# Preparing the keys of a second attention from the turned context that the first one left on chip

## What was changed

The first attention now keeps its turned context in the room of kT (pairs 6 and 7, each chunk as two stretches of 256 columns; the last chunk in pair 5), where the later stages find it, and its other large tiles move into the same tensor. project_keys neither loads nor turns the context. The work on one chunk's keys and values stands in a class Keys; projections, copies of K and copies of V are signalled by halves of a chunk (two tiles, one PSUM bank). Chunk 0 is projected and split during the last experts, chunk 1 projected at their end. The key turnings of the first step no longer come behind the queries of the second half of the tokens: those are projected within step 0. The splits of the other queries on GpSimd are spread over chunks 2 to 11 instead of 3 to 7. Products use two pairs of banks in turn. The room for the experts' weights (w_room) starts at pair 0 of kT instead of pair 4. The diff, cut to its core (blank lines left out):

```diff
...
+def turned_context(g, c, tile=None, rows=P):
+    if c == NCH:
+        room = g["kT"][:, 5, (NCH - 1) * BANK:(NCH - 1) * BANK + 2 * CR].bitcast(F32)
+        return room if tile is None else room[:, tile * P:tile * P + rows]
+    room = g["kT"][:, PAIRS - 2:PAIRS, c * BANK:(c + 1) * BANK].bitcast(F32)
+    return room if tile is None else room[:, tile // 2, tile % 2 * P:tile % 2 * P + rows]
...
-        kT = sb("a0_kT", [P, NK])
-        ms = sb("a0_ms", [P, MS, NK])
+        ms = g["kT"][:, 0:4, :].rearrange("p s n -> p (s n)").bitcast(F32).rearrange("p (m n) -> p m n", m=MS)
+        small = g["kT"][:, 4:6, :].bitcast(F32)
         pr = sb("a0_pr", [P, MS, NK])
         early_room = sb("a0_room", [P, HalfNorm.ROOM + Route.ROOM])
-        pT = sb("a0_pT", [P, TB, BANK])
+        pT = small[:, 1, 0:TB * BANK].rearrange("p (b n) -> p b n", b=TB)
...
-        xn = sb("a0_xn", [P, ST, D])
-        xnT = sb("a0_xnT", [P, S])
-        qT = sb("a0_qT", [P, S])
+        xn = small[:, 0, 0:S].rearrange("p (t d) -> p t d", d=D)
+        xnT = small[:, 0, S:2 * S]
+        qT = small[:, 0, 2 * S:3 * S]
...
+        def like_keys(c, bank):
+            return bank.rearrange("p (i n) -> p i n", i=2) if c < NCH else bank[:, 0:CR]
...
-                n = chunk_width(c)
-                pe.matmul(ps[SB + c % SB][:, 0:n], q_tile[:, 0, :], kT[:, c * BANK:c * BANK + n],
-                          start=True, stop=True).then_inc(scores_ready, 1)
+                pe.matmul(like_keys(c, ps[SB + c % SB]), q_tile[:, 0, :], turned_context(g, c), start=True,
+                          stop=True).then_inc(scores_ready, 1)
...
-                n = chunk_width(c)
                 act.wait_ge(chunk_turned, c + 1)
-                nc.scalar.activation(kT[:, c * BANK:c * BANK + n], ps[c % KB][:, 0:n], ACT.Copy).then_inc(k_kept, 1)
+                nc.scalar.activation(turned_context(g, c), like_keys(c, ps[c % KB]), ACT.Copy).then_inc(k_kept, 1)
...
+class Keys:
+    TILES = BANK // P
+    SIGNALS = ("kv_ready", "k_kept", "v_kept", "split_done")
+    def __init__(self, nc, g, signals):
+        self.nc, self.g = nc, g
+        self.left = g["on"][:, :, :, :].rearrange("p (s j) h d -> p s (j h) d", s=2)
+        self.kf, self.kn, self.vn, self.wT = g["k_nat"], g["k_parts"], g["vn"], g["wTq"]
+        self.bias = g["prefetched"].bias
+        self.kv_ready, self.k_kept, self.v_kept, self.split_done = signals
+    def tiles_of(self, c):
+        return [P] * self.TILES if c < NCH else [P] * (KT - self.TILES * NCH - 1) + [KR]
+    def put_rows(self, c):
+        n = len(self.tiles_of(c))
+        return [(0, n, P)] if n == self.TILES else [(0, n - 1, P), (n - 1, 1, KR)]
+    def half_rows(self, c, i):
+        return (2 * i, 2, P) if i == 0 or c < NCH else (2, 1, KR)
+    def constants(self, link):
+        for kn in self.kn:
+            link(self.nc.gpsimd.memset(kn[:, :, ONES_ROW:ONES_ROW + HD], 0.0))
+            link(self.nc.gpsimd.memset(kn[:, :, ONES_ROW:ONES_ROW + PARTS], 1.0))
+            link(self.nc.gpsimd.memset(kn[:, :, K_ROWS - HD:K_ROWS], 0.0))
+    def project(self, pe, c, j, bank):
+        tiles = self.tiles_of(c)
+        if j >= len(tiles):
+            return
+        if j % 2 == 0:
+            wait(pe, self.k_kept, 2 * (c - 1) + j // 2 + 1)
+            wait(pe, self.v_kept, 2 * (c - 1) + j // 2 + 1)
+        rows = tiles[j]
+        mm = pe.matmul(bank[0:rows, (j % 2) * 2 * D:(j % 2 + 1) * 2 * D], turned_context(self.g, c, j, rows),
+                       self.wT[:, 1:3, :], start=True, stop=True)
+        if j in (1, len(tiles) - 1):
+            mm.then_inc(self.kv_ready, 1)
+    def keep_k(self, dve, c, i, bank):
+        dve.wait_ge(self.kv_ready, 2 * c + i + 1)
+        if i == 0:
+            wait(dve, self.split_done, c - 1)
+        first, n, rows = self.half_rows(c, i)
+        kv = bank.rearrange("p (j w d) -> p j w d", w=2, d=D)
+        dst = self.kf[0:rows, c % 2, first * HEADS:(first + n) * HEADS, :].rearrange("p (j h) d -> p j (h d)", h=HEADS)
+        self.nc.vector.tensor_tensor(dst, kv[0:rows, 0:n, 0, :], self.bias[0:rows, 1:2, :].to_broadcast([rows, n, D]),
+                                     ALU.add).then_inc(self.k_kept, 1)
+    def keep_v(self, act, c, i, bank):
+        act.wait_ge(self.k_kept, 2 * c + i + 1)
+        first, n, rows = self.half_rows(c, i)
+        kv = bank.rearrange("p (j w h d) -> p j w h d", w=2, h=HEADS, d=HD)
+        self.nc.scalar.activation(self.vn[0:rows, c * self.TILES + first:c * self.TILES + first + n, :, 0:HD],
+                                  kv[0:rows, 0:n, 1, :, :], ACT.Copy).then_inc(self.v_kept, 1)
+    def split(self, pool, link, c):
+        nc, slot = self.nc, c % 2
+        pool.wait_ge(self.k_kept, 2 * c + 2)
+        def parts(eng_op):
+            for first, n, rows in self.put_rows(c):
+                hs = slice(first * HEADS, (first + n) * HEADS)
+                ins = eng_op(self.kf[0:rows, slot, hs, :], self.left[0:rows, slot, hs, :],
+                             lambda blk: self.kn[slot][0:rows, hs, blk * HD:(blk + 1) * HD])
+            return ins
+        for blk in K_FIRST:
+            last = parts(lambda k, rest, to: nc.gpsimd.tensor_copy(to(blk), k))
+            link.add(last)
+        link.sync()
+        link(parts(lambda k, rest, to: nc.gpsimd.tensor_tensor(rest, k, to(K_FIRST[0]), ALU.subtract)))
+        link(parts(lambda k, rest, to: nc.gpsimd.tensor_copy(to(K_SECOND), rest)))
+        parts(lambda k, rest, to: nc.gpsimd.tensor_tensor(to(K_THIRD), rest, to(K_SECOND), ALU.subtract)
+              ).then_inc(self.split_done, 1)
...
-            for c in range(2):
-                ahead.load_chunk(sp, a, c, c)
...
+            link = Link(pool, pool_step)
             route.clear()
             pool.wait_ge(norm.xn_ready, HT * (norm.no + 1))
+            keys.constants(link)
             ahead.constants(nc, g)
             pool.wait_ge(ahead.small_in, ahead.SMALL)
             nc.gpsimd.tensor_scalar(ahead.bias[:, 0, :], ahead.bias[:, 0, :], SCALE_1, 0.0, ALU.mult, ALU.add
                                     ).then_inc(bias_scaled, 1)
+            keys.split(pool, link, 0)
...
+                if n == 29:
+                    pe.wait_ge(queries.kept, queries.no + 1)
+                    for j in range(0, 2):
+                        keys.project(pe, 0, j, ps[7])
+                if n == 30:
+                    for j in range(2, Keys.TILES):
+                        keys.project(pe, 0, j, ps[0])
                 if n == 32:
                     pe.wait_ge(q_split, 1)
-                    turn_first_queries(pe, qn, identb, ps[0], qa_turned)
+                    pe.wait_ge(keys.v_kept, 1)
+                    turn_first_queries(pe, qn, identb, ps[7], qa_turned)
...
-            turn_result(1, ps[7])
+            for j in range(0, 2):
+                keys.project(pe, 1, j, ps[2])
+            pe.wait_ge(keys.v_kept, 2)
+            turn_result(1, ps[0])
+            for j in range(2, Keys.TILES):
+                keys.project(pe, 1, j, ps[3])
...
+                if n == 31:
+                    keys.keep_v(act, 0, 0, ps[7])
+                if n == 32:
+                    keys.keep_v(act, 0, 1, ps[0])
                 if n == STEPS - 1:
                     act.wait_ge(qa_turned, 1)
-                    nc.scalar.activation(padded(qa, 1), turned(ps[0], 1), ACT.Copy).then_inc(qa_kept, 1)
+                    nc.scalar.activation(padded(qa, 1), turned(ps[7], 1), ACT.Copy).then_inc(qa_kept, 1)
...
+                if n in (30, 31):
+                    keys.keep_k(dve, 0, n - 30, ps[7] if n == 30 else ps[0])
                 if n == STEPS - 1:
                     dve.wait_ge(qa_turned, 1)
-                    nc.vector.tensor_copy(padded(qa, 0), turned(ps[0], 0)).then_inc(qa_kept, 1)
+                    nc.vector.tensor_copy(padded(qa, 0), turned(ps[7], 0)).then_inc(qa_kept, 1)
...
+        SPREAD = range(2, CHUNKS - 1)
...
+            for c in range(1, CHUNKS):
                 wait(pool, keys_turned, GROUPS * (c - 1))
...
-            for c in range(CHUNKS):
-                split_keys(c)
-                if c == 3:
+                keys.split(pool, link, c)
+                if c == SPREAD.start:
                     pool.wait_ge(queries.kept, queries.no + 1)
-                if 3 <= c < 3 + len(OTHERS):
-                    for part in range(PARTS):
-                        split_query_part(nc.gpsimd, link, g, *OTHERS[c - 3], part)
+                if c in SPREAD:
+                    done = [len(OTHERS) * PARTS * (c - SPREAD.start + i) // len(SPREAD) for i in range(2)]
+                    for i in range(*done):
+                        split_query_part(nc.gpsimd, link, g, *OTHERS[i // PARTS], i % PARTS)
             nc.gpsimd.memset(vn[:, :, :, HD:HD + 1], 1.0)
...
-            def turn_chunk(c):
-                pe.wait_ge(chunk_in[c % 2], 16 * (c // 2 + 1 + (c == NCH)))
-                wait(pe, chunkT_kept, c - 1)
```

(162 more changed lines are left out.)

55 lines of the change are left out of this document (removed).

## What the kernel has to compute

```python
# layer 0: single-head attention, keys and values are the context itself
x = x + attn0(layernorm(x), ctx, ctx, mask)         # mask is 1024 x 6404
# layer 0: top 8 of 16 routed experts and a shared one, silu(x Wg) * (x Wu) Wd
x = x + experts(layernorm(x))
# layer 1: 16 heads of 8
qh = (layernorm(x) @ Wq.T + bq)                     # 1024 x 128
kh = (ctx @ Wk.T + bk)                              # 6404 x 128
vh = (ctx @ Wv.T + bv)
attn = softmax(einsum('bhqd,bhkd->bhqk', qh, kh) * 8 ** -0.5)
x = x + einsum('bhqk,bhkd->bhqd', attn, vh) @ Wo.T + bo
# layer 1: path choice by argmax, and a last layernorm
x = layernorm(x + collapsed) * gamma + beta
```

## The kernel as it stood

| what | value |
|---|---|
| median of 3 runs | 1465.74 us (1463.66 to 1471.94) |
| the profiled execution, its own time | 1464.62 us |
| its span | 1462.9 us |
| TensorE matmuls, busy | 1405.0 us (96%) |
| VectorE, busy | 1193.0 us (82%) |
| ScalarE, busy | 1080.7 us (74%) |
| GpSimd, busy | 103.2 us (7%) |
| mean granted TensorE clock | 0.989 of full speed |

### One profiled run, no edit

One profiled execution on the slowest core, in us unless ns is written; L12 is line 12 of the kernel. 1 busy time (PEld: TensorE's weight loads), 2 busy tenths in 40 slices (PEclk: granted clock), 3 DMA queues, 4 the chain that ended last, 5 costly groups with the idle time before them and its releaser, 6 DMA issues. The chain is left out here.

```text
span 1462.9 us, 32943 instructions
## 1 busy us (share of the span) xinstructions
PE 1405.0 (96%) x13801; PEld 588.6 (40%) x13801; DVE 1193.0 (82%) x1600; ACT 1080.7 (74%) x1898; POOL 103.2 (7%) x230
## 2 busy tenths in 40 slices
PE   8999999999888899999999999999999999999987
PEld 4778779444444223222222232222222322222244
DVE  5666675456568999999999999999999999999016
ACT  3231122422566799999999999999999999999972
POOL 0000000000684000000000000000000000000010
PEclk9999999999999799999999999999999999999998
DMA  8524200200110000000000000000000000000000
GB/s 274 199 91 162 109 1 1 83 28 0 45 35 3 17 2 2 2 2 2 2 2 2 1 2 2 2 1 2 2 2 1 2 2 2 2 2 2 2 2 15
DMA packets 30518, 40.35 MB, mean 28 GB/s; under 512 B 4705, under 2 KB 28066, under 8 KB 29602
## 3 DMA queue, kind: packets, MB, share of 16 engines
q1 hardware_dynamic: 30370, 38.25, 7.6%
HBM read 37.72 MB, written 0.52 MB: 26 GB/s over the span
## 5 line engine op out<-in xcount | busy, mean ns | idle before, releaser
L1798 ACT ACTIVATE probs<-banks 128x512 f32<-128x512 f32 (+1 forms) x1632 | 876.4, 633 | 30.7 <-PE banks L1698 25.2
L1840 DVE TENSOR_REDUCE x_cmax<-banks 128x2 f32<-128x986 f32 x780 | 859.6, 1176 | 11.8 <-PE banks L1713 10.1
L1731 PE MATMUL banks<-probs,v_nat 128*9 128x256 f32 x6464 | 511.4, 383 | 2.9 <-ACT probs L1798 0.9
L1698 PE MATMUL banks<-x_qb,kT 64*128 64x512 bf16 (+1 forms) x1632 | 324.1, 379 | 3.6 <-ACT probs L1798 3.6
L1713 PE MATMUL banks<-kT,x_qa 64*128 64x493 bf16 x1560 | 300.6, 382 | 6.2 <-DVE x_cmax L1840 5.5
L1713 PEld LDWEIGHTS banks<-kT,x_qa 64*128 64x128 bf16 x1560 | 75.1, 93 | 338.8 <-DVE x_cmax L1840 263.2
L1698 PEld LDWEIGHTS banks<-x_qb,kT 64*128 64x128 bf16 (+1 forms) x1632 | 144.1, 94 | 99.8 <-ACT probs L1798 45.2
L1731 PEld LDWEIGHTS banks<-probs,v_nat 128*9 128x9 f32 x6464 | 96.9, 88 | 206.9 <-issue 179.6
L758 ACT ACTIVATE a_pr<-a_ms,a_nmax 128x6404 f32<-128x6404 f32 x8 | 45.1, 5640 | 134.6 <-DVE a_nmax L628 134.6
L530 PE MATMUL banks<-a_pT,a_ctx 128*128 128x128 f32 (+1 forms) x816 | 109.8, 278 | 3.5 <-DVE a_pT L686 3.5
L686 DVE COPY a_pT<-banks 128x512 f32<-128x512 f32 (+1 forms) x104 | 69.0, 670 | 53.9 <-PE banks L489 53.8
(11 more groups left out here) (281 smaller groups left out, 878.9 us busy)
## 6 DMA issues: line engine op xcount, KB each, us to landing
a_ms<-in_fside_1xSxS_dram SPq DMA_DIRECT2D x6, 3202.0 KB, 10.4
a_ms<-in_fside_1xSxS_dram SPq DMA_DIRECT2D x12, 512.0 KB, 5.0
a_ctx<-in_ctx_dram SPq DMA_DIRECT2D x12, 256.0 KB, 5.5
p_chunk<-in_ctx_dram SPq DMA_DIRECT2D x12, 256.0 KB, 3.0
m_w<-in_L_ffn_w_gate_dram SPq DMA_DIRECT2D x15, 64.0 KB, 1.7
m_w<-in_L_ffn_w_up_dram SPq DMA_DIRECT2D x15, 64.0 KB, 2.1
m_w<-in_L_ffn_w_down_dram SPq DMA_DIRECT2D x15, 64.0 KB, 2.0
out_dram<-f_z SPq DMA_DIRECT2D x2, 256.0 KB, 2.3
```

Of the source, the lines that this page charges most:

```text
L1698: pe.matmul(bank[0:rows, :], kT[half, pair_of(u), kt * P:kt * P + rows], qb[half, u % 2, :], start=True, stop=True).then_inc(ring_ready, 1)
L1731: mm = pe.matmul(ps[ACC][at:at + HD + 1, first:first + n], vn[0:rows, kt, 2 * pair_of(u) + h, :], probs[0:rows, (u * KT + kt) % PB, h, fir ...
L1798: nc.scalar.activation(probs[0:rows, tile % PB, h, :], bank_of(item)[0:rows, :], ACT.Exp).then_inc(ring_done, 1)
L1840: nc.vector.tensor_reduce(cmax[:, u % 2, job // PIECES, job % PIECES, :], big[:, M_BANK + 2 * (n % 2):M_BANK + 2 * (n % 2) + 2, 0:PN], AX_ ...
```

## Timing with the edit

The kernel now needs 1.3% less time.

The changed kernel takes 1446.9 us (median of 4 runs, 1446.61 to 1447.11) against 1465.76 us before: the ratio is 0.9874, with a 95% interval of 0.9855 to 0.9892. Its profiled execution took 1446.94 us and has a span of 1445.2 us, so the two spans differ by 17.7 us.

A forecast was written before the change was run, and what follows sets the result against it. TensorE was taken to set the pace in key preparation, held back once a step. Steps -13, stage start -5.5 and chunk 0 in the experts +1.5 sum to -17, so 1449 us, range 1443 to 1457.

The forecast's parts named there:

- The step of 6.5 us: Key preparation: a step of one chunk falls from 8.09 us to four plain pairs of 1.63 us, 6.5 us.
- The start: Start of key preparation: second product some 5.5 us sooner; chunk 0's projection in the experts costs 1, perhaps 1.5 us.
- No change in the first attention: First attention: its scores read the same data in two stretches, with no change in time.
- that GpSimd keeps up: Key preparation: GpSimd, about 4.2 us of splitting with query splits spread, stays under 6.5 us a step.
- The forecast's -13: Key preparation: the ten steps from first product to 462.81 fall from 79.2 us to about 66, minus 13.
- Its two terms: Key preparation: minus 13 us for ten steps from the first product, and minus 5.5 for an earlier second product.

## Afterwards

### Why the time fell by 18.9 us, and which steps of the forecast held

The forecast was 1449 us, with 1443 to 1457 as its range; the kernel took 1446.9 us against 1465.8 before. The main cause is the shorter step of key preparation. TensorE is the busiest engine there, and it no longer waits once a step for ScalarE's copy of V, and no longer turns the context. The step of one chunk fell from 8.09 to 6.50 us, which over steps 1 to 9, the last of them shorter in both kernels, makes 13.67 us of the 17.7 by which the spans of the two profiled runs differ.

**The step of 6.5 us held.** The forecast read the plain pair of the old step (product, two turnings of keys, one projected tile) as 1.63 us and took four of them. The new step is four times 1.63. Of the 1.59 us saved in a step, the two parts were measured apart in the changed kernel. With keys and values handed over in whole chunks again, and no context turned, the step was 7.59 us, +1.09, and the kernel took 1456.4 us. With the four transposes added again and nothing else, it was 6.89 us, +0.39, and the kernel took 1450.9 us. Together 1.48 of 1.59; the last 0.11 was not run apart, but a short wait of the products' weight loads for ScalarE's copy of the turned context (1.3 us in 8 places before, 0.16 each) went as well. So the handover in halves is worth more than twice what not turning the context is worth on TensorE, by the step (1.09 against 0.39) and by the kernel's time (9.5 against 4.0 us). Loading the context and copying it out were hardly on the path of a step: TensorE waited there for no load, and with both gone and only the whole handover put back the wait was 1.05 us as before.

**Why the halves remove the wait.** Before, the projection of a chunk could begin only when the V of the whole chunk before it had left PSUM, and ScalarE made that copy behind the last turned keys of the step, so TensorE had nothing to do for 1.05 us. With halves, each bank is emptied while TensorE works on the other. Whether the halves are needed, or a whole copy of V ahead of the last turned keys would have done, no run shows. The copies cost more engine time (the copy of K 0.41 us for a half against 0.69 for a whole, of V 0.38 against 0.59), and it costs nothing, as VectorE (four reductions of 1.23 us and two halves, 5.7 us) and ScalarE (four copies of 1.02 us and two halves, 4.8 us) have room in a step of 6.5 us. The Trainium skill, "VectorE: DVE Perf Modes", section on the TRN2 errata, gives an fp32 tensor_tensor add (N+151)/0.96 ns; an estimate by it is 424 ns for a half of 256 and 691 ns for a whole of 512. The traces agree, with 410 to 430 and 690. By the same formula the part that does not grow with N is what makes two halves cost more than one whole.

**The start held by luck, as two terms were off and offset each other.** The forecast had the stage's second product of queries and keys 5.5 us sooner and gave 1.5 back for chunk 0 beside the experts, 4.0 net. It came at 382.05 instead of 386.32, 4.27 sooner. Counted from the stage's first instruction it came 6.64 us sooner, and the stage itself started 2.37 us later: 1.38 of that was there when the experts began (257.81 against 259.19 us), and 1.0 came during the experts. Chunk 0's work there costs more than that: without it the experts ended 1.74 us sooner. The kernel before lost about 0.7 us of the difference in a stretch at a lower clock (0.91 on average from 250 to 270 us); a kernel with the changed experts and the same stretch took 0.69 us longer over them. The forecast also read one row wrongly: it had the first turning of keys in the kernel before follow VectorE's adding of the bias to the second half's queries (378.28 us), but that turning began at 378.17, behind TensorE's own projection of these queries. And TensorE still waits 2.05 us for ScalarE's copies of V in front of the first product, 1.47 of it for a copy behind a table load of 1.28 us. With chunk 0's work moved back to the start of key preparation the first product came 2.84 us later and the kernel took 1449.6 us: the 1.74 us beside the experts buy back TensorE's wait for GpSimd's first split of keys (4.3 us long), of which 2.24 us stood as idle time ahead of the first turning.

**No change in the first attention: this missed by 1.4 us.** The forecast put this term at nothing. The stage's score matmuls read their keys in two stretches and kept their median of 592 ns. But its first tiles ran 1.4 us behind those of the kernel before, with VectorE waiting 3.6 us for the mask's DMA where it waited 1.8 us before. It stayed behind: all five traces of kernels with the new layout have the experts begin at 259.2 to 259.7 us. One trace of before does not settle whether the layout or the loads' own timing does it; this stays open.

**The step that failed: that GpSimd keeps up.** The forecast held GpSimd's work, with the query splits spread over ten chunks, against a step of 6.5 us. That held from step 1 to step 9, where TensorE never waited for it, but the last steps are shorter (step 10 took 4.50 us), and the forecast put no term there. The query splits spread over chunks 2 to 11 reach into the short steps at the end, and the split of the last chunk's keys came late: TensorE waited 1.42 us, then the granted clock fell from 2.4 to 1.2 GHz about 6 us before the stage's end, where before it had fallen only in its last 2 us. The end of the stage took 14.12 us instead of 12.93, +1.19. With the splits gathered early again it took 12.77 us, and with whole chunks, whose longer steps let GpSimd keep up, 12.92. Spreading them still paid: gathered behind chunks 3 to 7, where GpSimd has about 8 us of work against a step of 6.5, the kernel took 1451.3 us; its steps were 3.7 us longer and its end 1.35 shorter, 2.4 net, and the rest of the loss of its profiled run lay in stages that the two kernels share.

**The sum.** By spans: -4.27 to the second product, -14.18 from there to step 10, +1.19 at the end of the stage, -0.44 in the rest, -17.7 in all against a forecast of -17. The forecast's -13 was for the ten steps from the first product, which took 65.35 us instead of 79.20, -13.85. Its two terms overlap from the first product to the second, but that stretch took 2.71 us before and 3.04 after, so counting it twice cost 0.3. The closeness of the sum is in part luck: the steps gave 0.85 more than forecast and the end of the stage took 1.19 back, with no term for it. The medians differ by 18.9 us, as the runs of before spread over 8 us and its profiled one, 1464.6, lies below its median.

### What to carry to other kernels

Where the busiest engine waits once per loop for a buffer to be emptied, look whether the emptying stands behind the last work of the step; copies by half a buffer, each with a signal of its own, removed a wait of 1.05 us a step here, more than dropping the four transposes did (0.39). A shorter step shrinks the room of every helper engine: work that fit in 8.1 us of GpSimd made TensorE wait when the step became 6.5 us, and spreading it gained 2.4 us. Work that is spread should be held against the last steps too, which are shorter than the others; a spread that ends before them was not run here.

### What the runs showed of the hardware

One wait of TensorE can cost more than its length. With the query splits gathered, after 1.62 us of idle time in a stretch with next to no other gaps, the granted clock went from 1.00 to 0.50 over 3 us, and a pair of fp32 projections took 1.22 us instead of 0.70. That step took 9.61 us instead of 6.50, so the lower clock cost about as much as the wait. At the end of key preparation an idle time of 1.42 us, behind short waits of 0.18 and 0.27 us, was followed by the lower clock already before the next stage began. Two more kernels with such an idle time there, 1.41 and 1.45 us, show the same; with idle times of 0.34 us (handover in whole chunks) and 0.41 us (query splits gathered) at the same place the clock stayed at 1.00 up to the last 2 us of the stage. The last feed-forward stage, the same code in all kernels, had a granted clock of 1.00, 0.89 or 0.69 over the same 15 us in different runs, and the time from the second attention's start to the end varied with it: 984.9, 986.7 and 988.8 us. Small differences between kernels are therefore better read stage by stage. The Trainium skill, "TensorE: Matmul & The Clock Gate", section on why this matters for kernels, advises against idle gaps between bursts of matmuls for the sake of the clock. The traces agree in this, and the gaps of 1.42 and 1.62 us after which the clock fell here are shorter than the ones it warns of.
